# Two more fours on VectorE, and weight work moved from VectorE and TensorE to GpSimd and DMA

## The chip, the core and the metric

The kernel runs on one core of a Trainium2 chip. Its engines are TensorE (PE in the profile; PEld is its weight load), VectorE (DVE), ScalarE (ACT), GpSimd (POOL) and SyncE (SP), each with its own instruction stream, kept in step by semaphores. The metric is the device time of one launch in microseconds (us).

## The reference

Two batches of 2048 rows of 512 features pass through a gated cross attention with 77 text tokens and then through a feed-forward part with simulated 8-bit quantisation.

```python
# in every case below, LN is a layer norm without weights
txt_proj  = einsum('btd,de->bte', textual_features, Ws)        # 2 x 77 x 512
feat_proj = einsum('bfd,de->bfe', LN(x), W)                    # 2 x 2048 x 512
h   = tanh(txt_proj[:, None] + feat_proj[:, :, None] + b)      # 2 x 2048 x 77 x 512
rho = einsum('bftd,d->bft', h, w) + mask
att = softmax(rho)                                             # over the 77 tokens
txt_h = einsum('bft,btd->bfd', att, textual_features)
x = x + tanh(g_xattn) * (tanh(txt_h . Wcw + bcw) * LN(x) + tanh(txt_h . Wcb + bcb))
xq = fake_quant(LN(x))                                         # one scale for the tensor
h  = fake_quant(silu(xq @ wq(w_gate).T) * (xq @ wq(w_up).T))
x  = x + tanh(g_ffn) * (h @ wq(w_down).T)
# wq(w) = clip(round(w / s)) * s with s = max|row| / 127
```

Nearly all of the time is the tanh: 2 x 77 x 512 x 2048 values.

## The kernel before

**Phases and pieces.** A phase is a batch and a chunk of 128 of the 512 columns: eight phases, four per batch (`PHASE_OF`). Within a phase each of the 77 tokens gives a *piece* of 128 x 2048 values, tanh(feature + text bias of this token). TensorE scores a piece (`score`, L1444): it multiplies it with the column of w and adds it into PSUM banks that hold rho of the batch. There are 616 pieces (`PIECES`), 308 per batch, in an order fixed at build time (`PLAN`); p is the place in that order.

**Two ways to a piece.** ScalarE makes most of them by its tanh (L786) into a ring of four slots: its piece a waits until piece a-4 of the ring is scored (`slot_free`). The others are made in *fours*, because tanh(f+a) = 1 - 2/(1+exp(2f)exp(2a)). With E = exp(2f), one exponential per phase on ScalarE (`exp_e`, L769), and c = exp(-2a) per token (`ctab`), the weighted sum over four tokens is a cubic in E over the product of the four (E+c). VectorE makes the denominator d as a polynomial with coefficients `coef` by Horner's rule: three two-input steps of 128x2048 (`x_poly`, L1017 and L1020), then in `x_recip` an addition (L1026) and the reciprocal (L1028). The pieces of four g are then term 0 = 1/d, term 1 = E/d (`x_term`, L1041, VectorE), and terms 2 and 3, one more factor E each, on GpSimd (`pooled_terms`, L657 and L659) while VectorE is in the reciprocal of four g+1. TensorE scores the terms with the numerator's coefficients, which GpSimd computes into `wterm` (`tables`, L608, some 36 small operations a build) and puts in place per four (`slide`, L647). The last four of a batch has its terms 2 and 3 on VectorE (L1047). `GROUPS` says how many fours a phase has: 31 in all. d lies in one of two buffers (`poly[g % 2]`), term 1 in one buffer (`lead`) for all fours, so VectorE's product of four g waits for GpSimd's terms of four g-1 (`tails_done`).

**The order.** `make_plan` is a planner: with costs per step it walks VectorE's work through time, gives each VectorE operation (`X_OPS`) a place p and merges ScalarE's pieces and the terms into `PLAN`. Each engine loops over p; VectorE does at every p first the chores due there and then the operations of the fours. Chores have tables of their own: `MAX0_AT` (row maxima, L925), `BIAS_AT` (the bias of a text chunk, L945, at p = 13, 19, 25), the copy of the product `crow` (L1153, p = 30), `STATS_AT`, `NORM_AT`, `COPY_AT` (batch 1's layer norm: L912, L920, L1052), copies of projected features (`copy_feat`, L876), `RHO_AT`, `SHIFT_AT`, `SUMS_AT` (softmax of batch 0). TensorE has its own: `project_text(e)` at p = 10, 16, 22 (L1367; that at 22 waits for the bias of chunk 2), `project` (L1360), the product for `crow` at p = 27 (L1484), transposes. A feature copy that is the last of a phase lets ScalarE take that phase's exponential 8 places later (`EXP_E_AT`).

**Weights.** Fifteen jobs (`JOBS`: eleven pairs of gate and up rows, four of down rows) load 128 rows from SP, and VectorE quantises them in four steps (`quantise_weights`): row maximum (L1111), its reciprocal (L1115, L1117), scaling (L1122), clipping to bf16 (L1132). TensorE transposes the blocks into PSUM (L1469) and VectorE copies them out (`copy_weights`). `JOB_AT` gives each job its places.

Of the kernel before, what the change touches and what calls it, by code (L numbers as in the profile page):

```python
# [7 lines left out]
def flamingo_gated_block(nc, x, ctx_in, q_mask, g_xattn, g_ffn, Ws, W, w, b, Wcw, bcw, Wcb, bcb,  # L8
# [36 lines left out]
    GROUPS = (3, 4, 4, 4, 4, 4, 4, 4)  # L45
# [9 lines left out]
    TAILS_TO = [g - POOLED_TO[g] for g in range(NG + 1)]  # L55
    KG = -(-T // 32)
# [8 lines left out]
    with stack:  # L65
# [245 lines left out]
        NORM_AT = {172 + 6 * i: i for i in range(BT)}  # L311
# [5 lines left out]
        for ph in range(B * EC):  # L317
            turns = {3: (-17, -9, 16, 26), 4: (10, 22, 34, 52), 5: (20, 30, 40, 50)}.get(ph, (10, 20, 30, 40))
# [21 lines left out]
        MSTD_AT, SD_AT, SCOL_AT = 520, 545, PIECES - 10  # L340
# [7 lines left out]
        def make_plan():  # L348
            step, exp_e, clamp = 1.9, 1.9, 1.25
            poly, recip, prod, pooled = 7.06, 14.16, 2.25, 4.65  # L350
# [30 lines left out]
            for g in range(NG):  # L381
# [1234 lines left out]
```

## Time and profile before

| | us |
|---|---|
| median of three runs | 1245.12 (1244.52 to 1245.41) |
| the profiled execution | 1245.07 |
| its span, first to last instruction | 1243.0 |
| attention part (fours, tanh, scores) | about 49 to 982 |
| ScalarE tanh over 128x2048, 483 of them | 915.9 busy |
| VectorE reciprocals, 31 of them | 401.5 busy |
| GpSimd, all | 347.4 busy |

The profile is one execution. Busy time is the sum of an engine's instruction spans; the chain of waits goes back from the last instruction to what released each step. An idle time is put down to the engine that came last. Idle time of an engine that does not bound the kernel costs nothing by itself. The lines L... are those of the kernel before.

### The profile page before, as it was taken

Reading aid. Unit: us, or ns where it says so; the run is one execution under the profiler, and the core shown is the slowest. Engines: PE = TensorE matmul, PEld = TensorE weight load, DVE = VectorE, ACT = ScalarE, POOL = GpSimd, SP = SyncE. Lnnn points to the kernel's source line nnn. Section 1 sums busy time; section 2 is a strip of 40 time slices with the busy share of each in tenths; the row PEclk is TensorE's granted clock in tenths of the full one; section 3 lists DMA queues with packets and bytes.
Section 4 is the critical chain, followed back from the end, with each engine's and each line's share of the span. In section 5 each row is a group of like instructions: output and inputs, shape, how many; then the busy total and the mean of one; then the engine's idle time right before and its main releaser. Section 6 shows DMA issues by size and latency. Waiting matters only on the chain.

```text
span 1243.0 us, 17281 instructions
## 1 busy us (share of the span) xinstructions
PE 1047.8 (84%) x7117; PEld 326.8 (26%) x7139; DVE 1132.5 (91%) x966; ACT 1118.7 (90%) x741; POOL 347.4 (28%) x245
## 2 busy tenths in 40 slices
PE   7888679887967898689769977987767799999998
PEld 5322112121211221112112211221111464444543
DVE  7699999999999999899899999999999578888767
ACT  4999999999999999999999999999999655554795
POOL 5206963335333333033333332333353200000000
PEclk9999999999999999999999999998999999999999
DMA  7000101100001000000000001000000037532396
GB/s 248 2 17 1 35 17 60 47 31 1 18 26 35 26 1 20 16 1 1 1 18 18 17 18 41 24 25 24 1 1 1 27 86 210 143 88 69 117 354 215
DMA packets 44979, 65.14 MB, mean 52 GB/s; under 512 B 18875, under 2 KB 20939, under 8 KB 44901
## 3 DMA queue, kind: packets, MB, share of 16 engines
q1 hardware_dynamic: 44128, 63.72, 16.5%
q8 instruction: 56, 0.92, 0.3%
q10 hardware_dynamic: 197, 0.32, 0.1%
q14 instruction: 22, 0.18, 0.0%
q0 software_dynamic: 576, 0.01, 0.0%
HBM read 46.20 MB, written 14.16 MB: 49 GB/s over the span
## 4 chain that ended last, share of the span: by engine, by line
ACT 65%; PE 21%; DVE 6%; POOL 5%; issue 3%; DMA 0%; POOLq 0%; ACTq 0%; DVEq 0%
ACT big L786 63%; PE ps L1568 11%; PE ps L1585 6%; POOL aux L608 3%; PE ps L1444 2%; POOL big L657 1%; DVE bn L912 1%; POOL big L659 1%; PE ps L1360 1%; ACT big L769 1%; PE ps L1545 0%; DVE big L1020 0%; DVE big L1304 0%; DVE wgu L920 0%; ACT aux L769 0%
## 5 line engine op out<-in xcount | busy, mean ns | idle before, releaser
L786 ACT ACTIVATE big<-big,atxt 128x2048 f32<-128x2048 f32 x483 | 915.9, 1987 | 0.4 <-PE ps L1444 0.4
L1444 PE MATMUL ps<-big,wslide 128*32 128x512 f32 x3936 | 518.3, 614 | 161.6 <-ACT big L786 158.6
L1028 DVE RECIPROCAL big<-big 128x2048 f32<-128x2048 f32 x31 | 401.5, 12953 | 1.1
L1444 PEld LDWEIGHTS ps<-big,wslide 128*32 128x32 f32 x3936 | 91.5, 110 | 536.0 <-ACT big L786 447.0
L1444 PE MATMUL ps<-big,xflat 128*32 128x512 f32 x992 | 134.2, 614 | 15.7 <-POOL big L657 12.3
L1568 PE MATMUL ps<-aux,wgu 128*128 128x512 bf16 x666 | 146.0, 379 | 0.7
L1360 PE MATMUL ps<-big,aux 128*128 128x512 f32 x256 | 140.4, 638 | 1.5 <-ACT big L698 1.2
L657 POOL TENSOR_TENSOR big<-big 128x2048 f32<-128x2048 f32 x15 | 68.5, 4565 | 225.4 <-DVE big L1026 193.6
L833 ACT ACTIVATE aux<-ps,xflat 128x512 f32<-128x512 f32 x88 | 60.4, 687 | 68.8 <-PE ps L1568 64.0
L1020 DVE SCALAR_TENSOR_TENSOR big<-big,aux 128x2048 f32<-128x2048 f32 x46 | 108.2, 2352 | 1.6
L1568 PEld LDWEIGHTS ps<-aux,wgu 128*128 128x128 bf16 x680 | 66.5, 98 | 80.0 <-DMA aux<-aux 0.2
L1304 DVE SCALAR_TENSOR_TENSOR big<-ps,xflat,aux 128x512 f32<-128x512 f32 x88 | 66.0, 750 | 17.5 <-PE ps L1568 13.3
L1585 PE MATMUL ps<-wd,wgu 128*128 128x512 bf16 x344 | 75.6, 379 | 0.4
L659 POOL TENSOR_TENSOR big<-big 128x2048 f32<-128x2048 f32 x15 | 68.7, 4578 | 1.2
L1360 PEld LDWEIGHTS ps<-big,aux 128*128 128x128 f32 x256 | 39.1, 188 | 98.9 <-issue 97.1
L1307 DVE TENSOR_REDUCE xflat<-big 128x1 f32<-128x512 f32 x88 | 60.4, 686 | 3.0
L657 POOL TENSOR_TENSOR big<-big,wd 128x2048 f32<-128x2048 f32 x7 | 32.0, 4567 | 104.2 <-DVE big L1026 53.0
L657 POOL TENSOR_TENSOR big<-big,aux 128x2048 f32<-128x2048 f32 x7 | 31.9, 4552 | 104.3 <-DVE big L1026 88.4
L1444 PEld LDWEIGHTS ps<-big,xflat 128*32 128x32 f32 x992 | 28.0, 110 | 93.7 <-issue 58.4
L844 ACT ACTIVATE big<-big,gmax 128x1408 int16<-128x1408 f32 x32 | 46.2, 1454 | 3.5 <-DVE gmax L1267 3.5
L1585 PEld LDWEIGHTS ps<-wd,wgu 128*128 128x128 bf16 x352 | 34.4, 98 | 41.3
L647 POOL COPY xflat<-aux 128x16 f32<-128x16 f32 x31 | 11.0, 358 | 114.3 <-PE ps L1444 114.3
(200 smaller groups left out, 921.5 us busy)
## 6 DMA issues: line engine op xcount, KB each, us to landing
aux<-in_x_dram SPq DMA_DIRECT2D x96, 256.0 KB, 2.9
out_dram<-aux SPq DMA_DIRECT2D x32, 256.0 KB, 3.6
hidden_spill<-big SPq DMA_DIRECT2D x6, 768.0 KB, 4.5
big<-hidden_spill SPq DMA_DIRECT2D x6, 768.0 KB, 6.7
wgu<-in_x_dram SPq DMA_DIRECT2D x11, 256.0 KB, 7.4
aux<-in_L_ffn_w_gate_dram SPq DMA_DIRECT2D x11, 256.0 KB, 2.6
aux<-in_L_ffn_w_up_dram SPq DMA_DIRECT2D x11, 256.0 KB, 3.0
aux<-in_L_ffn_w_down_dram SPq DMA_DIRECT2D x4, 704.0 KB, 4.2
```

The source lines that it names most:

```text
L657: nc.gpsimd.tensor_tensor(term(g, 2), term(g, 1), e, ALU.mult).then_inc(pooled_ready, 1)
L659: nc.gpsimd.tensor_tensor(term(g, 3), term(g, 2), e, ALU.mult).then_inc(pooled_ready, 1)
L786: nc.scalar.activation(slot(a), feat[:, ph % 2, :], ACT.Tanh, bias=atxt[:, e, bt * T + t:bt * T + t + 1]).then_inc(tanh_done, 1)
L833: nc.scalar.activation(sg[:, m % 2, :], bank(m % 3), ACT.Silu, scale=sgux[:, i, 0:1])\
L1020: v.scalar_tensor_tensor(d, d, co[k], e, ALU.add, ALU.mult).then_inc(poly_step, 1)
L1028: v.reciprocal(d, d).then_inc(recip_ready, 1)
L1304: v.scalar_tensor_tensor(h_slots[:, rb % SLOTS, i, :], bank(3 + m % 3), sgux[:, i, 1:2], sg[:, m % 2, :], ALU.mult, ALU.mult).then_inc(h_r ...
L1307: v.tensor_reduce(hm[:, m:m + 1], h_slots[:, rb % SLOTS, i, :], AX, ALU.max, apply_absolute_value=True).then_inc(dve_step, 1)
L1360: last = mm(bank(FB[n % 2]), w_sb[:, k, e * P:(e + 1) * P], xnT[:, k, part * 512:(part + 1) * 512], start=(k == 0), stop=(k == EC - 1), sk ...
L1444: last = mm(bank(k)[32 * part:32 * part + 32, :], rows, piece[:, part * 512:(part + 1) * 512], start=opens, stop=True, skip_group_check=True)
L1568: last = mm(bank(3 * g + m % 3), wgu8[:, 2 * k + g, i * P:(i + 1) * P], xqT[:, rb % 2, k, :], start=(k == 0), stop=(k == EC - 1))
L1585: last = mm(bank(n % 6), hq[:, q % 2, i, j * P:(j + 1) * P], wd[:, i, :], start=(i == 0), stop=(i == IC - 1))
```

## The change

- `GROUPS` becomes (3, 4, 4, 4, 5, 4, 5, 4): 33 fours, so 475 pieces through the ring in place of 483.
- The denominator is now built by its factors, d = (E+c1), then times (E+c0), (E+c2) and (E+c3), with the four values straight from `ctab`; `coef` and the table operations for it go. The first factor E+c1, the *base*, is made by GpSimd (`base(g+2)`, behind the pair of products of four g). For the first four of a phase and for four 1 (`OPENER`) VectorE makes it. VectorE's last factor stands in `x_recip`, where the addition was.
- Scaling of the weights (step 2) moves to GpSimd (`scale_weights`, behind the base). A job is now bound to a four (`JOB_G`): VectorE does the steps 0 and 1 just ahead of `x_recip`, the last step just behind the reciprocal.
- The transposes of weights leave TensorE and VectorE: SP issues a DMA transpose from `wq_sb` into `wgu` or `wd`.
- Batch 1's rows are normalised every 5 places and not 6, and the projection for phase 4 stands at earlier places, so its exponential goes from p = 300 to p = 285.
- The planner's costs follow: a first four 2.45 more, polynomial 4.72, reciprocal 15.22 with 2.0 more for a four that has a job. `SD_AT` goes from 545 to 578.

The diff, cut to what the text speaks of:

```diff
-    GROUPS = (3, 4, 4, 4, 4, 4, 4, 4)
+    GROUPS = (3, 4, 4, 4, 5, 4, 5, 4)
...
+    OPENER = [g == GROUP0[PHASE_OF[g]] or g == 1 for g in range(NG)]
+    OPENERS_TO = [sum(OPENER[:g]) for g in range(NG + 1)]
...
-        NORM_AT = {172 + 6 * i: i for i in range(BT)}
+        NORM_AT = {172 + 5 * i: i for i in range(BT)}
...
-            turns = {3: (-17, -9, 16, 26), 4: (10, 22, 34, 52), 5: (20, 30, 40, 50)}.get(ph, (10, 20, 30, 40))
+            turns = {3: (-17, -9, 16, 26), 4: (7, 17, 26, 37), 5: (20, 30, 40, 50)}.get(ph, (10, 20, 30, 40))
...
-        JOB_AT = (50, 66, 100, 268, 290, 390, 406, 422, 438, 454, 470, 486, 502, 518, 532)
-        QUANT_AT = {at + k: (job, k) for job, at in enumerate(JOB_AT) for k in range(4)}
-        WT_AT = {at + 3 + BEHIND + h: (job, h) for job, at in enumerate(JOB_AT) for h in range(2)}
-        WCOPY_AT = {later(at + 4 + BEHIND): job for job, at in enumerate(JOB_AT)}
+        JOB_G = (4, 5, 6, 11, 12, 13, 19, 20, 21, 22, 23, 24, 25, 26, 27)
+        WT_PARTS = [1 if kind == "d" else 2 for kind, _ in JOBS]
...
-            step, exp_e, clamp = 1.9, 1.9, 1.25
-            poly, recip, prod, pooled = 7.06, 14.16, 2.25, 4.65
+            step, exp_e, clamp = 1.9, 1.9, 2.45
+            poly, recip, prod, pooled = 4.72, 15.22, 2.25, 4.65
...
-                ops.append((run(recip), "recip", g))
+                ops.append((run(recip + (2.0 if g in JOB_G else 0.0)), "recip", g))
+                if g in JOB_G:
+                    free += 0.8
...
+        QUANT_AT = {}
+        for job, g in enumerate(JOB_G):
+            at = {k: p for p, k, n in X_OPS if n == g and k in ("poly", "recip")}
+            QUANT_AT.setdefault(at["recip"] + 1, []).append((job, 3))
...
+        def c_of(g, i):
+            ph = PHASE_OF[g]
+            t = 4 * (g - GROUP0[ph]) + i
+            return ctab[:, ph % EC, ph // EC, t:t + 1]
...
+            def transpose_weights(job):
+                kind, row = JOBS[job]
+                cols = slice(row * P, (row + 1) * P)
+                if kind == "d":
+                    tails_done(sp, GROUP0[EC] - 1)
+                    sp.dma_start_transpose(wd[:, :, cols], wq_sb[:, 0:I]).then_inc(wq_copied, 16)
+                else:
+                    sp.wait_ge(first_done, 1)
+                    for g in range(2):
+                        sp.dma_start_transpose(wgu8[:, g::2, cols], wq_sb[:, g * D:(g + 1) * D]).then_inc(wq_copied, 16)
...
+                for job, step in QUANT_AT.get(p, ()):
+                    if step == 3:
+                        sp.wait_ge(wq_ready, job + 1)
+                        transpose_weights(job)
+                        if job + 1 < NJOB:
+                            weight_in(job + 1)
...
-                tt(co[:, :, 3, :], sm[:, :, :, 0], sm[:, :, :, 1], ALU.add)
-                tt(co[:, :, 0, :], pr[:, :, :, 0], pr[:, :, :, 1], ALU.mult)
-                tt(co[:, :, 2, :], sm[:, :, :, 0], sm[:, :, :, 1], ALU.mult)
-                tt(co[:, :, 2, :], co[:, :, 2, :], pr[:, :, :, 0], ALU.add)
-                tt(co[:, :, 2, :], co[:, :, 2, :], pr[:, :, :, 1], ALU.add)
-                tt(co[:, :, 1, :], w[:, :, 0, :, 0, 0], w[:, :, 0, :, 1, 0], ALU.add)
...
-                pool.wait_ge(poly_step, 4 * (g + 1) + 4)
+                pool.wait_ge(poly_step, 3 * (g + 2))
...
+            def base(g):
+
+                ph = PHASE_OF[g]
+                pool.wait_ge(ctab_ready, 1 if ph == 0 else 2)
+                pool.wait_ge(e_ready, ph + 1)
+                pool.wait_ge(poly_step, 3 * g)
+                if g >= 2:
+                    pool.wait_ge(lead_ready, g - 1)
+                    tails_done(pool, g - 2)
+                    pool.wait_ge(scored, POS[g - 2, 2] + 1)
+                nc.gpsimd.tensor_scalar(poly[g % 2], E_HOME[ph], 1.0, c_of(g, 1), ALU.mult, ALU.add).then_inc(base_ready, 1)
+
+            def scale_weights(job):
+                kind, _ = JOBS[job]
+                part = I if kind == "d" else D
+                pool.wait_ge(wt_step, 4 * job + 3)
+                for c in range(WT_PARTS[job]):
+                    row_part = wstage[:, c * part:(c + 1) * part]
+                    last = nc.gpsimd.tensor_scalar(row_part, row_part, wsc[:, 2 + c:3 + c], MAGIC, ALU.mult, ALU.add)
+                last.then_inc(wt_step, 1)
...
+                if g + 2 < NG and not OPENER[g + 2]:
+                    base(g + 2)
+                if g + 1 in JOB_G:
+                    scale_weights(JOB_G.index(g + 1))
...
             def x_poly(g):
 
                 ph = PHASE_OF[g]
-                j = g - GROUP0[ph]
                 e, d = E_HOME[ph], poly[g % 2]
                 if g == GROUP0[ph]:
                     dve.wait_ge(e_raw, ph + 1)
                     v.tensor_scalar(e, e, math.exp(-2 * LIMIT), math.exp(2 * LIMIT), ALU.max, ALU.min).then_inc(e_ready, 1)
                 dve.wait_ge(e_ready, ph + 1)
-                dve.wait_ge(coef_ready, ph + 1)
-                if g >= 2:
-                    dve.wait_ge(scored, POS[g - 2, 2] + 1)
-                    tails_done(dve, g - 2)
-                co = [coef[:, ph, m, j:j + 1] for m in range(4)]
-                v.scalar_tensor_tensor(d, e, co[3], e, ALU.add, ALU.mult).then_inc(poly_step, 1)
-                for k in (2, 1):
-                    dve.wait_ge(poly_step, 4 * g + 3 - k)
-                    v.scalar_tensor_tensor(d, d, co[k], e, ALU.add, ALU.mult).then_inc(poly_step, 1)
+                dve.wait_ge(ctab_ready, 1 if ph == 0 else 2)
+                if OPENER[g]:
+                    if g >= 2:
+                        dve.wait_ge(scored, POS[g - 2, 2] + 1)
+                        tails_done(dve, g - 2)
+                    v.tensor_scalar(d, e, c_of(g, 1), None, ALU.add).then_inc(base_first, 1)
+                    dve.wait_ge(base_first, OPENERS_TO[g] + 1)
+                else:
+                    dve.wait_ge(base_ready, g + 1 - OPENERS_TO[g])
+                for n, i in enumerate((0, 2)):
+                    if n:
+                        dve.wait_ge(poly_step, 3 * g + n)
+                    v.scalar_tensor_tensor(d, e, c_of(g, i), d, ALU.add, ALU.mult).then_inc(poly_step, 1)
 
             def x_recip(g):
-                d, ph = poly[g % 2], PHASE_OF[g]
-                j = g - GROUP0[ph]
-                dve.wait_ge(poly_step, 4 * g + 3)
-                v.tensor_scalar(d, d, coef[:, ph, 0, j:j + 1], None, ALU.add).then_inc(poly_step, 1)
-                dve.wait_ge(poly_step, 4 * g + 4)
+                d = poly[g % 2]
+                dve.wait_ge(poly_step, 3 * g + 2)
+                v.scalar_tensor_tensor(d, E_HOME[PHASE_OF[g]], c_of(g, 3), d, ALU.add, ALU.mult).then_inc(poly_step, 1)
+                dve.wait_ge(poly_step, 3 * g + 3)
                 v.reciprocal(d, d).then_inc(recip_ready, 1)
...
-                elif step == 2:
-                    dve.wait_ge(wt_step, lead + 3)
-                    for c in range(parts):
-                        row_part = wstage[:, c * part:(c + 1) * part]
-                        last = v.tensor_scalar(row_part, row_part, wsc[:, 2 + c:3 + c], MAGIC, ALU.mult, ALU.add)
-                    last.then_inc(wt_step, 1)
                 else:
                     dve.wait_ge(wt_step, lead + 4)
                     if job:
-                        dve.wait_ge(wq_transposed, job)
+                        dve.wait_ge(wq_copied, 16 * sum(WT_PARTS[:job]))
...
-            def copy_weights(job):
-                kind, row = JOBS[job]
-                cols = slice(row * P, (row + 1) * P)
-                dve.wait_ge(wq_transposed, job + 1)
-                if kind == "d":
-                    tails_done(dve, GROUP0[EC] - 1)
-                    move(wd[:, 0:8, cols], bankb(WB[0]).rearrange("p (j c) -> p j c", j=8))
-                    move(wd[:, 8:IC, cols], bankb(WB[1])[:, 0:(IC - 8) * P]
-                         .rearrange("p (j c) -> p j c", j=IC - 8)).then_inc(wq_copied, 1)
-                else:
...
+                            if g in JOB_G:
+                                quantise_weights(JOB_G.index(g), 0)
+                                quantise_weights(JOB_G.index(g), 1)
...
-            def transpose_weights(job, half):
-                kind, _ = JOBS[job]
-                if half == 0:
```

## Rows read from the trace of the kernel before

**Rows 1.** The page's first part: each engine's busy time and share of the span.

```profile
PE 1047.8 (84%) x7117; PEld 326.8 (26%) x7139; DVE 1132.5 (91%) x966; ACT 1118.7 (90%) x741; POOL 347.4 (28%) x245
```

**Rows 2.** Chain in order of time, three ScalarE pieces: start, length (us), engine, line.

```profile
...
248.88 1.80 ACT big L769
...
501.91 1.80 ACT big L769
...
862.79 119.44 ACT big L786 x63
...
```

**Rows 3.** Timeline of VectorE, 913 to 985 us: start, length, line, operation, [idle before].

```profile
...
913.96 2.29 DVE L1041 TENSOR_TENSOR big<-big,aux 128x2048 f32<-128x2048 f32 x1
...
923.32 1.29 DVE L1026 TENSOR_SCALAR big<-big,aux 128x2048 f32<-128x2048 f32 x1
...
937.69 2.29 DVE L1041 TENSOR_TENSOR big<-big,aux 128x2048 f32<-128x2048 f32 x1
...
983.48 1.41 DVE L1234 TENSOR_SCALAR big<-ps,negm 128x512 f32<-128x512 f32 x2 [14.00 <-PE ps L1444]
...
```

**Rows 4.** Instruction groups of VectorE: busy us, mean ns of one, idle before.

```profile
...
L1122 DVE TENSOR_SCALAR aux<-aux,wsc 128x512 f32<-128x512 f32 x22 | 9.7, 482 | 0.3
...
L876 DVE TENSOR_SCALAR wgu<-ps 128x1024 bf16<-128x1024 bf16 x11 | 7.4, 675 | 4.5 <-PE ps L1469 4.5
...
```

**Rows 5.** Timeline of VectorE, 69 to 480 us.

```profile
...
69.10 0.37 DVE L945 TENSOR_SCALAR atxt<-ps,cols 128x154 f32<-128x154 f32 x1
...
71.29 12.95 DVE L1028 RECIPROCAL big<-big 128x2048 f32<-128x2048 f32 x1
...
89.10 0.48 DVE L1153 COPY crow<-ps 128x308 f32<-128x308 f32 x1 [1.06 <-PE ps L1484]
...
103.00 12.95 DVE L1028 RECIPROCAL big<-big 128x2048 f32<-128x2048 f32 x1
...
177.39 2.28 DVE L1041 TENSOR_TENSOR big<-big,wd 128x2048 f32<-128x2048 f32 x1
...
203.73 1.20 DVE L1111 TENSOR_REDUCE wsc<-aux 128x2 f32<-128x1024 f32 x1
...
206.97 0.69 DVE L912 BATCH_NORM_STATS2 bn<-aux 128x6 f32<-128x512 f32 x1
...
248.02 12.95 DVE L1028 RECIPROCAL big<-big 128x2048 f32<-128x2048 f32 x1
...
344.11 0.63 DVE L876 TENSOR_SCALAR big<-ps 128x512 f32<-128x512 f32 x1
...
478.41 12.95 DVE L1028 RECIPROCAL big<-big 128x2048 f32<-128x2048 f32 x1
...
```

**Rows 6.** Timeline of TensorE, 77 to 90 us.

```profile
...
77.07 1.32 PE L1367 MATMUL ps<-aux,big 128*128 128x154 f32 x8
...
86.69 2.37 PE L1484 MATMUL ps<-aux 128*128 128x154 f32 x16
...
```

**Rows 7.** Busy time per stretch (clock follows POOL), then ScalarE's timeline.

```profile
...
173.00:175.00 2.00, 2.00 (x14) 0.34 (x7) 1.75 (x2) 1.60 (x2) 2.00 (x1) 0.50 0.00 0
...
174.93 26.61 ACT L786 ACTIVATE big<-big,atxt 128x2048 f32<-128x2048 f32 x14 [0.40 <-PE ps L1444]
...
```

**Rows 8.** Timeline of GpSimd, 118 to 172 us.

```profile
...
118.83 0.53 POOL L608 TENSOR_TENSOR aux<-ctab,cpair 128x12 f32<-128x12 f32 x2
...
128.24 4.48 POOL L608 TENSOR_TENSOR aux<-aux,bcast 128x12 f32<-128x12 f32 x4
...
166.92 4.55 POOL L657 TENSOR_TENSOR big<-big 128x2048 f32<-128x2048 f32 x1
...
```

**Rows 9.** Instruction groups of GpSimd: one input, two inputs.

```profile
...
L659 POOL TENSOR_TENSOR big<-big 128x2048 f32<-128x2048 f32 x15 | 68.7, 4578 | 1.2
...
L587 POOL COPY aux<-cols 128x1024 f32<-128x1024 f32 x1 | 1.0, 1036 | 0.0
...
```

**Rows 10.** DMA issues: queue, kind, count, median us from issue to landing.

```profile
...
aux<-aux SPq DMA_TRANSPOSE x28, 2.4
...
```

More of the change, by code:

```diff
@@ L242, in flamingo_gated_block @@
         prod_ready = sem("prod_ready")
+        base_ready = sem("base_ready")
+        base_first = sem("base_first")
         tanh_done = sem("tanh_done")
@@ L339, in flamingo_gated_block @@
         SUMS_AT = {PER_B + at: (0, c) for c, at in enumerate((46, 52, 78, 84))}
-        MSTD_AT, SD_AT, SCOL_AT = 520, 545, PIECES - 10
+        MSTD_AT, SD_AT, SCOL_AT = 520, 578, PIECES - 10
         EXP_E_AT = {13: 0}
@@ L636, in tables @@
                     for i in range(2):
-                        tt(w[:, :, 0, :, q, i], co[:, :, 0, :], ones, ALU.mult)
+                        tt(w[:, :, 0, :, q, i], pr[:, :, :, 0], pr[:, :, :, 1], ALU.mult)
                 for e in range(e0, e1):
@@ L1182, in _ @@
                         copy_feat(f)
-                if p in WCOPY_AT:
-                    copy_weights(WCOPY_AT[p])
-                if p in QUANT_AT:
-                    quantise_weights(*QUANT_AT[p])
+                for job, step in QUANT_AT.get(p, ()):
+                    quantise_weights(job, step)
                 if p in RHO_AT:
@@ L1211, in _ @@
                 if p == SD_AT:
+                    dve.wait_ge(wq_ready, NJOB)
                     v.tensor_copy(sd_bc, sd[:, :].unsqueeze(2).to_broadcast([P, EC, P])).then_inc(sd_spread, 1)
@@ L1454, in transpose_scores @@
                 last.then_inc(rho_transposed, 1)
-            def transpose_weights(job, half):
-                kind, _ = JOBS[job]
-                if half == 0:
-                    pe.wait_ge(wq_ready, job + 1)
-                    if job:
-                        pe.wait_ge(wq_copied, job)
-                    else:
-                        pe.wait_ge(atxt_ready, EC)
-                if kind == "d":
-                    chunks = [(c // 8, (c % 8) * P, c * P) for c in range(IC)]
-                else:
-                    chunks = [(0, (2 * k + g) * P, g * D + k * P) for k in range(EC) for g in range(2)]
-                for bk, col, src in chunks[4:] if half else chunks[:4]:
-                    last = nc.tensor.transpose(bankb(WB[bk])[:, col:col + P], wq_sb[:, src:src + P], identb[:, :])
-                if half:
-                    last.then_inc(wq_transposed, 1)
             for p in range(PIECES):
@@ L1511, in _ @@
             pe.wait_ge(scol_ready, 1)
-            pe.wait_ge(wq_copied, NJOB)
+            pe.wait_ge(wq_copied, 16 * sum(WT_PARTS))
             pe.wait_ge(feat_ready, len(FEATS))
@@ L1535, in _ @@
             pe.wait_ge(alpha_ready, 1)
-            pe.wait_ge(wq_copied, IC + EC)
             def first_rows(t):
```

14 lines of the change are left out of this document (3 added, 11 removed).

## The prediction

> **What bounds the kernel now.** Read first the busy line of the page [rows 1]: in a span of 1243.0 us VectorE and ScalarE are both at nine tenths, TensorE below, GpSimd at 28%. The chain in order of time [rows 2] says which one sets the end. Up to 982.2 us it is ScalarE's tanh over 128x2048 (L786), in runs without a gap: the last run is 63 pieces in 119.44 us, so a piece costs **1.896 us** end to end. Then come the softmax tail and the feed-forward part, which the diff leaves alone. So the attention part ends when ScalarE has done its pieces, as long as nothing makes it wait. VectorE makes the other pieces, in fours: 31 reciprocals. A four without chores starts every 937.69-913.96 = 23.73 us [rows 3]: a product and three two-input steps 9.4, one addition 1.3, reciprocal 13. VectorE stands for 14.0 us at the end, until TensorE has the last scores [rows 3]. The two engines are close to parity, and where VectorE is late for a thing that ScalarE or TensorE needs at once, ScalarE's ring (four slots, four pieces, 7.6 us) is all the cover there is.
>
> **The gain by totals.** NG goes from 31 to 33, so ScalarE has 475 ring pieces and not 483: 8 x 1.896 = **-15.2 us**. VectorE gets 2 x 23.73 = +47.5; in the 24 groups that are no opener the addition leaves (1.3 each [rows 3]; the step in its old place is one of the three): -31; scaling of the gate and up weights -9.7 and copying them out of PSUM -7.4 [rows 4], some 7 more for the four down jobs. About -8. By totals everything fits and the kernel would take 1230. The order of the work says otherwise. I evaluated `make_plan` with the old and the new constants (arithmetic of the code: it gives the order, and no time here is from it) and walked the three early places where the order changes, with durations of the trace.
>
> **Place 1: a text bias behind the first reciprocal.** With the new constants recip(0) falls on p=18 and not 19. The bias of text chunk 2 (due at p=19, run at 69.10) and a feature copy, which the trace has ahead of the reciprocal at 71.29 [rows 5], now come behind it. The reciprocal is sooner by these two (0.9) and runs 70.4 to 83.35; the bias is done at 83.75. TensorE, at p=22, waits for this bias before `project_text(3)`, which it ran at 77.07 [rows 6]. It stands for 6.7 us; ScalarE's four slots are full at 83.6. From `project_text(3)` to the end of the crow product took 77.07 to 89.06 [rows 6], of which 11.4 is work at full clock. After 3.4 us of standing at 168 to 171.5 TensorE was granted 0.50 (1.2 of 2.4 GHz) over 173 to 175 [rows 7]; I count half clock for 3.5 us here too, which adds 1.75. Crow product done: 83.75+11.4+1.75 = 96.9 and not 89.06. VectorE copies it (89.10) and gets from there to reciprocal 1 in 103.00-89.10 = 13.9 [rows 5], less one row maximum that now comes later, 13.3: **reciprocal 1 at 110.2 and not 103.0**.
>
> **Place 2: GpSimd's tables.** Behind reciprocal 1 GpSimd forms products (0,2) and (0,3), then tables for phases 1 to 3, products of group 1, tables of batch 1, products of group 2. From reciprocal 1 to the end of (2,2) at 171.5 it has no rest: 68.5 us [rows 5, 8]. A table operation takes 0.31 alone (two in 0.53 and a gap at 118.83), and over 1 when VectorE runs two-input steps beside it (four in 4.48 at 128.24) [rows 8]. The change takes six operations out of each build, 12 x 0.31 = -3.7, and puts one base in. **The base** (one-input, 128x2048, GpSimd) is in no row. Near rows: a one-input copy of 128x1024 in 1.036, so 2.1 for twice that, and a two-input product at 4.57 [rows 9]. I take 2.2, as the form is nearest to the copy, and keep 1.9 to 4.6 for the range. The Trainium skill's page "GPSIMD Engine Reference", section "3. Performance versus the Vector engine", has bodies of up to two operations bound by the port at 1.03 cycles per element at 1.2 GHz; an estimate from that page is 1.8 us. Chain: 68.5-3.7+2.2 = 67.0, so (2,2) is there at 110.2+67.0 = 177.2, and (2,3) at 181.8. TensorE now wants (2,2) behind the 54th ring piece of ScalarE, where it stood behind the 60th: 11.4 us sooner, and it comes 5.7 later. In the trace ScalarE had already run out of slots there, for 0.40 us at 174.93 [rows 7].
>
> **Place 3: VectorE up to the exponential of phase 2.** Its product (3,1) waits for (2,3); the base of group 4, next on GpSimd, takes the port first: 181.8+2.2 = 184.0 (177.39 before [rows 5]). From there to reciprocal 6 the trace has 248.02-177.39 = 70.6 [rows 5]. Less three additions (3.9), two statistics, a feature copy and a weight copy (0.6 each, 2.4), plus 3.0 of weight steps (a whole job is 203.73 to 206.97, 3.2, of which first steps 1.6 and last step 0.7 stay [rows 5]; here three first, two last, for one whole): 67.3. Reciprocal 6: 251.3 to 264.25. The last feature copy for phase 2 came ahead of it; now, at p=126, it comes behind it (recip(6) moves from p=132 to 123), after a statistic and a last weight step: 264.25+0.6+0.7+0.6 = **266.2**. ScalarE's exponential of phase 2 waits for this copy. It ran at 248.88 [rows 2] and is now two pieces sooner in the order: 245.1 with no new wait. So ScalarE has lost **21.1 us** by then. In which parts, at the three places, does not matter: the copy fixes it.
>
> **After that** the loss is neither won back nor much increased. From reciprocal 6 to the end of reciprocal 14 VectorE took 478.41+12.95-248.02 = 243.3 [rows 5]; less six additions 7.8, an idle 1.2 and a whole job 3.2, plus weight steps 7.6, three statistics 1.8 and two feature copies 1.2, it needs 241.7 to the copy for phase 4's exponential: 493.0. ScalarE gets there without new waits at 501.91-15x1.896-1.3 = 472.2 [rows 2], the 1.3 being a wait before phase 3's exponential that the trace has (a copy behind a reciprocal, at 344.11 [rows 5]) and the new order has not. Loss 20.8: no more. So the closer normalisation and the sooner exponential of phase 4 cost nothing and give nothing. In batch 1 the same count puts the copies for phases 5 and 7 1 us behind and 3 us ahead of ScalarE: +0.9. Sum: -15.2-1.3+21.1+0.9 = **+5.5 us**.
>
> **What I cost at nothing.** Transposes of weights by DMA: 26, behind SP's waits for `wq_ready`; the next job needs them a group (over 22 us) later, and such a transfer lands in 2.4 us in the feed-forward part [rows 10]. The loads of weights and of x tiles queue behind them on SP and have a group's time too. TensorE gives up 15 jobs of small transposes and is not the bound. The last weight step waits for GpSimd's scaling: a pair of products 9.3, base 2.2, scaling some 1.5 at the copy's rate [rows 9] end with the reciprocal of 12.95. If the base is slow, this cover goes first.
>
> **Rivals.** (a) *The tables run free*, the one that ends on the other side. If VectorE's changed steps leave GpSimd its 0.31 per operation, a build takes 11 us and not 20; then the reciprocals set the pace, (2,2) comes about 15 us sooner, and the time is 1236. It is faster by over 2.5 us from a chain of under 59 us in place of 67. For it: operations at 0.31 are in the trace. Against: the stretched ones are too, and VectorE's steps beside them stay two-input. The Trainium skill's page "SBUF — State Buffer", section "SBUF: two separate sides", calls the shared port pair an exclusive lock that the first to start holds for its whole instruction. By that rule the tables stay stretched, and the trace agrees (four in 4.48 us). (b) *The bias costs nothing*: reciprocal 1 starts at 102.4, the loss is 13.3, the time 1243. Against: 83.75 is past 77.07. (c) *The base is slow.* It starts 9.4 us into a reciprocal of 12.95, so it fits up to 3.5. At the product's 4.57 it holds the port against product (g,1) for 1.0 us in nine groups, and scaling at that rate ends 3.5 late in 15 jobs: 9+53 = 62 us, 1313. At 3.5 only the scaling is late, by 1.5 each: 1273. By the lock rule above such an overlap blocks VectorE in full; no row has a long one-input operation beside a two-input step. (d) That the fours bring ScalarE nothing, as VectorE is behind, is my forecast itself.
>
> **How the numbers follow.** The profiled execution took 1245.07 with its span of 1243.0, the median of three runs is 1245.12, so the sum goes on either: 1245.1+5.5 = **1251**. Its own range is 1245 to 1258 (clock at place 1, -1.7; tables, 4 either way; base up to 3.0). Chances: forecast 0.55, (a) 0.14, (b) 0.15, (c) 0.16. About 0.2%, 2.5 us, is what a measurement can tell from no change. Slower: 0.47 of the forecast and all of (c), 0.63; within: 0.08 of the forecast and 0.09 of (b), 0.17; faster: (a) and the rest of (b), 0.20. The range reaches from 1236, half of (a), to 1275, the milder half of (c).
>
> **What would show it.** Right: TensorE standing 6.7 us before `project_text(3)`; reciprocal 1 near 110; ScalarE's tanh idle for 10 us or more, put down to TensorE; its exponential of phase 2 near 266, put down to VectorE's copy. Wrong: reciprocal 1 before 104 (b); (2,2) before 168 (a); a base over 3.5 us, with VectorE idle before its products (c). If the tanh runs without idle time and VectorE ends before 965, the gain by totals stands: 1230.

## The result and the profile after

The changed kernel takes **1258.01 us** in the median (1257.11 to 1258.72), the kernel before beside it 1245.26 (1244.52 to 1246.05). The ratio is 1.0101 with a 95% interval of [1.0089, 1.0113]. It is slower by 12.8 us; the forecast was slower by 5.5. The profiled execution has a span of 1255.3 us. The lines L... of this part are those of the changed kernel: L831 is ScalarE's tanh, L814 its exponential, L1068 and L1073 VectorE's factors, L1075 the reciprocal, L1088 and L1094 the products of a four on VectorE, L921 a copy of features, L1475 the scores, L677 and L679 GpSimd's products, L691 its bases, L634 its tables, L990 VectorE's text biases, L1182 its copy of `crow`, L1109 its copies of batch 0's scores, L1398 and L1498 TensorE's products for the text and for `crow`, L1391 its projection of features. In the experiments the numbers are shifted by the lines that an edit adds (L833 in bias_first is the tanh L831; L788 in the kernel before with two lines more is its tanh L786).

The page's first part, and the group of the ring pieces (busy us, mean ns, idle before):

```profile
PE 1039.2 (83%) x7007; PEld 323.2 (26%) x7007; DVE 1128.7 (90%) x913; ACT 1104.4 (88%) x733; POOL 429.6 (34%) x283
...
L831 ACT ACTIVATE big<-big,atxt 128x2048 f32<-128x2048 f32 x475 | 901.2, 1987 | 23.8 <-PE ps L1475 23.8
```

Against [rows 1], ScalarE and VectorE are each busy for less, in a span that is 12 us longer. The work has gone as planned; standing time has come in. ScalarE's timeline gives every stop of its tanh and of its exponentials ([rows 7] has a stop of the kernel before, [rows 2] its exponentials); columns are start, length, line, operation, count, [idle before and who ended it]:

```profile
88.77 11.47 ACT L831 ACTIVATE big<-big,atxt 128x2048 f32<-128x2048 f32 x6 [4.82 <-PE ps L1475]
148.87 24.72 ACT L831 ACTIVATE big<-big,atxt 128x2048 f32<-128x2048 f32 x13 [4.99 <-PE ps L1475]
179.65 20.93 ACT L831 ACTIVATE big<-big,atxt 128x2048 f32<-128x2048 f32 x11 [6.06 <-PE ps L1475]
204.10 60.83 ACT L831 ACTIVATE big<-big,atxt 128x2048 f32<-128x2048 f32 x32 [3.52 <-PE ps L1475]
...
264.98 1.91 ACT L814 ACTIVATE big<-big 128x2048 f32<-128x2048 f32 x1
...
494.53 1.91 ACT L814 ACTIVATE big<-big 128x2048 f32<-128x2048 f32 x1 [0.54 <-DVE big L921]
...
544.41 17.15 ACT L831 ACTIVATE big<-big,atxt 128x2048 f32<-128x2048 f32 x9 [4.43 <-PE ps L1475]
...
634.58 1.91 ACT L814 ACTIVATE aux<-big 128x2048 f32<-128x2048 f32 x1 [0.24 <-DVE big L921]
...
854.39 1.91 ACT L814 ACTIVATE aux<-big 128x2048 f32<-128x2048 f32 x1 [3.26 <-DVE big L921]
...
958.42 36.06 ACT L831 ACTIVATE big<-big,atxt 128x2048 f32<-128x2048 f32 x19
```

The tanh ends at 994.48, where it ended at 982.2 before: 12.3 us later, the whole of what the two spans differ by. The first four stops make 4.82+4.99+6.06+3.52 = 19.4 us, the later four 0.54+4.43+0.24+3.26 = **8.5 us**. These 27.9, less the 1.7 that the kernel before has (0.40 and 1.33) and less the 15.2 of the eight pieces, are 11.0 of the 12.3; the tanh also starts 0.4 later, and the last 0.9 was not followed up. The forecast had 21.1 for the loss up to phase 2 and 0.9 for what follows. So the reader has two things to test: whether the three early places are what costs the 19.4, and where the 8.5 come from.

**The early places.** VectorE's timeline (it answers to [rows 5]):

```profile
70.78 12.95 DVE L1075 RECIPROCAL big<-big 128x2048 f32<-128x2048 f32 x1
83.65 0.28 DVE L990 TENSOR_SCALAR atxt<-ps,cols 128x154 f32<-128x154 f32 x1
...
96.86 0.48 DVE L1182 COPY crow<-ps 128x308 f32<-128x308 f32 x1 [2.60 <-PE ps L1498]
...
110.18 12.95 DVE L1075 RECIPROCAL big<-big 128x2048 f32<-128x2048 f32 x1
...
180.80 2.29 DVE L1088 TENSOR_TENSOR big<-big,wd 128x2048 f32<-128x2048 f32 x1 [5.90 <-POOL big L679]
185.08 4.74 DVE L1068 SCALAR_TENSOR_TENSOR big<-wd,ctab,big 128x2048 f32<-128x2048 f32 x2 [1.98 <-POOL big L691]
...
250.18 12.95 DVE L1075 RECIPROCAL big<-big 128x2048 f32<-128x2048 f32 x1
...
264.26 0.68 DVE L921 TENSOR_SCALAR big<-ps 128x512 f32<-128x512 f32 x1
```

TensorE's timeline at place 1, and its busy time and granted clock in one stretch (us, busy, clock, DMA share, GB/s), beside [rows 6] and [rows 7]:

```profile
84.07 2.39 PE L1398 MATMUL ps<-aux,big 128*128 128x154 f32 x8 [6.58 <-DVE atxt L990]
```

```profile
84.00:86.00 2.00, 1.93 (x7) 0.50 0.00 0
```

GpSimd's timeline at places 2 and 3 (beside [rows 8]):

```profile
119.85 1.97 POOL L691 TENSOR_SCALAR big<-big,ctab 128x2048 f32<-128x2048 f32 x1 [0.30 <-POOL big L679]
...
128.42 0.23 POOL L634 TENSOR_TENSOR aux<-ctab,bcast 128x15 f32<-128x15 f32 x1
128.74 2.48 POOL L634 TENSOR_TENSOR aux<-ctab,cpair 128x15 f32<-128x15 f32 x2
...
149.81 5.03 POOL L634 TENSOR_TENSOR cpair<-ctab 128x20 f32<-128x20 f32 x4
...
171.55 4.50 POOL L677 TENSOR_TENSOR big<-big 128x2048 f32<-128x2048 f32 x1
...
180.97 3.98 POOL L691 TENSOR_SCALAR big<-wd,ctab 128x2048 f32<-128x2048 f32 x1 [0.30 <-POOL big L679]
```

TensorE stands for the bias, its clock falls to 0.50 (1.2 of 2.4 GHz) behind that stop, reciprocal 1 starts at 110.18, and the second table build holds GpSimd from 149.81 to 171.4, so that the products (2,2) come at 171.55.

**The batch boundary**, where the rest begins: VectorE, then TensorE.

```profile
503.87 4.69 DVE L1094 TENSOR_TENSOR big<-big,wd 128x2048 f32<-128x2048 f32 x2 [7.18 <-PE ps L1475]
...
538.11 2.06 DVE L1109 TENSOR_SCALAR big<-ps,negm 128x512 f32<-128x512 f32 x3
...
663.70 0.17 DVE L921 TENSOR_SCALAR sgu<-wsc 128x2 f32<-128x2 f32 x1 [1.90 <-POOL aux L699]
...
679.51 0.69 DVE L921 TENSOR_SCALAR big<-ps 128x512 f32<-128x512 f32 x1 [3.39 <-PE ps L1391]
```

```profile
498.39 1.07 PE L1475 MATMUL ps<-big,wslide 128*32 128x512 f32 x8 [3.27 <-ACT big L831]
500.28 1.94 PE L1475 MATMUL ps<-big,wslide 128*32 128x512 f32 x8 [0.82 <-ACT big L831]
501.99 1.80 PE L1475 MATMUL ps<-big,xflat 128*32 128x512 f32 x8
...
539.00 3.64 PE L1475 MATMUL ps<-big,xflat 128*32 128x512 f32 x16 [5.48 <-DVE big L1109]
```

Term 2 of group 14, which VectorE makes (L1094), goes into the buffer of term 0, which TensorE has still to score (p=287; the row at 501.99). Ahead of that TensorE wants the pieces p=285 and 286, and these stand in ScalarE's order behind the exponential of phase 4, which the change puts at p=285. It waits for a copy that VectorE makes behind reciprocal 14. So VectorE waits 7.18 us for work that waited for VectorE. In the kernel before, the exponential was at p=300, behind that term (p=295), and the same pair of products ran without a wait:

```profile
497.96 4.69 DVE L1047 TENSOR_TENSOR big<-big,wd 128x2048 f32<-128x2048 f32 x2
```

### The profile page after: what moved, and what is told of

Its sections match the earlier page's. It is cut to its first block, busy times and chain, and to the rows that moved or that the text cites. A ratio compares the mean times of both kernels' runs of the same rounds, so it can differ in the third digit from the quotient of the medians.

```text
span 1255.3 us, 17096 instructions
## 1 busy us (share of the span) xinstructions
PE 1039.2 (83%) x7007; PEld 323.2 (26%) x7007; DVE 1128.7 (90%) x913; ACT 1104.4 (88%) x733; POOL 429.6 (34%) x283
## 4 chain that ended last, share of the span: by engine, by line
ACT 39%; DVE 24%; PE 21%; POOL 10%; issue 5%; DMA 0%; POOLq 0%; ACTq 0%; DVEq 0%
ACT big L831 38%; PE ps L1579 12%; DVE big L1075 7%; PE ps L1596 6%; DVE big L1068 5%; DVE big L1073 3%; POOL big L679 3%; POOL big L677 3%; POOL aux L634 2%; PE ps L1475 1%; DVE big L1088 1%; DVE bn L957 1%; POOL big L691 1%; DVE wsc L1158 1%; DVE big L921 1%
## 5 line engine op out<-in xcount | busy, mean ns | idle before, releaser
L831 ACT ACTIVATE big<-big,atxt 128x2048 f32<-128x2048 f32 x475 | 901.2, 1987 | 23.8 <-PE ps L1475 23.8
L1475 PE MATMUL ps<-big,wslide 128*32 128x512 f32 x3872 | 508.0, 613 | 159.2 <-ACT big L831 157.5
L1075 DVE RECIPROCAL big<-big 128x2048 f32<-128x2048 f32 x33 | 427.4, 12953 | 1.1
L1475 PEld LDWEIGHTS ps<-big,wslide 128*32 128x32 f32 x3872 | 91.3, 110 | 541.7 <-ACT big L831 444.4
L1475 PE MATMUL ps<-big,xflat 128*32 128x512 f32 x1056 | 145.6, 625 | 32.1 <-POOL big L677 25.0
L677 POOL TENSOR_TENSOR big<-big 128x2048 f32<-128x2048 f32 x17 | 77.6, 4563 | 215.7 <-DVE big L1073 207.1
L1391 PE MATMUL ps<-big,aux 128*128 128x512 f32 x256 | 141.7, 643 | 2.1 <-ACT big L743 1.2
L1068 DVE SCALAR_TENSOR_TENSOR big<-big,ctab 128x2048 f32<-128x2048 f32 x34 | 79.9, 2350 | 0.8
L679 POOL TENSOR_TENSOR big<-big 128x2048 f32<-128x2048 f32 x17 | 77.7, 4573 | 1.3
L677 POOL TENSOR_TENSOR big<-big,wd 128x2048 f32<-128x2048 f32 x7 | 32.0, 4575 | 104.1 <-DVE big L1073 79.8
L1391 PEld LDWEIGHTS ps<-big,aux 128*128 128x128 f32 x256 | 39.8, 191 | 98.3 <-issue 94.9
L1475 PEld LDWEIGHTS ps<-big,xflat 128*32 128x32 f32 x1056 | 30.8, 112 | 120.9 <-issue 79.1
L677 POOL TENSOR_TENSOR big<-big,aux 128x2048 f32<-128x2048 f32 x7 | 32.0, 4566 | 85.1 <-DVE big L1073 74.8
L1088 DVE TENSOR_TENSOR big<-big 128x2048 f32<-128x2048 f32 x17 | 38.9, 2286 | 1.5 <-POOL big L679 1.1
```

What stands on the lines that cost most here:

```text
L677: nc.gpsimd.tensor_tensor(term(g, 2), term(g, 1), e, ALU.mult).then_inc(pooled_ready, 1)
L679: nc.gpsimd.tensor_tensor(term(g, 3), term(g, 2), e, ALU.mult).then_inc(pooled_ready, 1)
L831: nc.scalar.activation(slot(a), feat[:, ph % 2, :], ACT.Tanh, bias=atxt[:, e, bt * T + t:bt * T + t + 1]).then_inc(tanh_done, 1)
L1068: v.scalar_tensor_tensor(d, e, c_of(g, i), d, ALU.add, ALU.mult).then_inc(poly_step, 1)
L1075: v.reciprocal(d, d).then_inc(recip_ready, 1)
L1391: last = mm(bank(FB[n % 2]), w_sb[:, k, e * P:(e + 1) * P], xnT[:, k, part * 512:(part + 1) * 512], start=(k == 0), stop=(k == EC - 1), sk ...
```

## Experiments

All times are medians; ratios are against the kernel before, run beside each (1245.1 to 1245.5 us).

### Place 1: the bias ahead of reciprocal 0

```diff
         PLAN, X_OPS = make_plan()
+        LATER = {('recip', 0): 19}
+        X_OPS = [(LATER.get((k, g), p), k, g) for p, k, g in X_OPS]
```

> The changed kernel with reciprocal 0 moved from p=18 back to p=19, so that the bias of text chunk 2 and one feature copy stand ahead of it on VectorE. Theory (places 1 to 3 are a chain, each four behind the last): TensorE's wait of 6.6 us before project_text(3) and ScalarE's idle 4.82 us at 88.77 are gone, reciprocal 1 starts near 102.4 and not 110.18, the exponential of phase 2 near 257 and not 264.98; 7.8 us off 1258, 1250. Rival (VectorE's total work is the bound and the gaps of ScalarE are only its echo, or GpSimd's tables set the pace whatever comes before them): the gaps move to a later place, 1257 to 1258.

Measured: **1249.09**, ratio 1.0032 [1.0019, 1.0044]. ScalarE's timeline:

```profile
140.78 24.71 ACT L833 ACTIVATE big<-big,atxt 128x2048 f32<-128x2048 f32 x13 [2.24 <-PE ps L1477]
172.06 20.94 ACT L833 ACTIVATE big<-big,atxt 128x2048 f32<-128x2048 f32 x11 [6.56 <-PE ps L1477]
...
257.21 1.91 ACT L816 ACTIVATE big<-big 128x2048 f32<-128x2048 f32 x1 [0.37 <-DVE big L923]
```

The stop at 88.77 is gone, the one behind it falls from 4.99 to 2.24, and the exponential of phase 2 comes at 257.21. A 0.3 us bias behind a 13 us reciprocal costs 8.9 us at the end. (The edit also puts one feature copy of 0.68 us back ahead of the reciprocal; what TensorE waits for at 84.07 is the bias, L990.) The gaps did not move elsewhere, so the rival falls.

The same thing the other way round, one line of the change put into the kernel before:

```diff
         PLAN, X_OPS = make_plan()
+        LATER = {('recip', 0): 18}
+        X_OPS = [(LATER.get((k, g), p), k, g) for p, k, g in X_OPS]
```

> The kernel before with one thing of the change alone: reciprocal 0 at p=18 and not 19, ahead of the bias of text chunk 2. Theory (place 1 costs by itself): TensorE stands 6.7 us before project_text(3), reciprocal 1 starts near 110 and not 103.0, the products (2,2) come 7 us later and ScalarE loses 7 us in its tanh that nothing gives back: 1252. Rival (the bias costs nothing, as VectorE has room behind it): 1245.

Measured: **1253.44**, ratio 1.0067 [1.0054, 1.0080], 8.0 us. TensorE stands 6.57 us for the bias, and ScalarE's timeline has:

```profile
88.47 11.47 ACT L788 ACTIVATE big<-big,atxt 128x2048 f32<-128x2048 f32 x6 [5.24 <-PE ps L1446]
...
182.75 73.94 ACT L788 ACTIVATE big<-big,atxt 128x2048 f32<-128x2048 f32 x39 [3.21 <-PE ps L1446]
```

With the old tables, the old denominator and 31 fours the bias costs nearly the same. It needs no part of the change but its place.

### Place 2: the tables of batch 1 built later

```diff
-                if g == 1:
+                if g == 13:
                     tables(1, 0, EC)
```

> The changed kernel with the tables of batch 1 built by GpSimd behind the products of group 13 and not behind those of group 1. Theory (the second table build, 149.81 to 171.4, holds up the products of group 2 by 9.6 us and through T1(3) and the base of group 4 VectorE by 8.0 us): (2,2) starts at 162 and not 171.55, T1(3) at 175, reciprocal 4 at 186, ScalarE's idle 6.06 at 179.65 is gone and that at 204.10 is under 2 us; exponential of phase 2 at 257; 1250. Rival (the bias alone is the cause and the tables are hidden behind reciprocals): 1257 to 1258. Rival (the table build at its new place collides with the batch boundary): gap of ScalarE at 544 grows, over 1258.

Measured: **1249.03**, ratio 1.0033 [1.0020, 1.0045]. GpSimd, then ScalarE:

```profile
162.20 4.57 POOL L677 TENSOR_TENSOR big<-big 128x2048 f32<-128x2048 f32 x1 [9.74 <-DVE big L1073]
...
486.77 2.30 POOL L634 TENSOR_TENSOR aux<-aux,cpair 128x20 f32<-128x20 f32 x1
```

```profile
149.13 106.13 ACT L831 ACTIVATE big<-big,atxt 128x2048 f32<-128x2048 f32 x56 [5.11 <-PE ps L1475]
257.27 1.91 ACT L814 ACTIVATE big<-big 128x2048 f32<-128x2048 f32 x1 [2.01 <-DVE big L921]
```

(2,2) starts at 162.20, and now waits for VectorE's last factor and not for GpSimd; ScalarE's stops at 179 and 204 are gone; what is left is 2.01 before the exponential. The two places are worth 8.9 and 9.0 us by themselves. Behind group 13, where GpSimd has no products to form for group 14, no engine's wait is put down to the build.

### The boundary and phase 7

First the copies of batch 0's scores alone:

```diff
         PLAN, X_OPS = make_plan()
+        LATER = {('poly', 16): 311}
+        X_OPS = [(LATER.get((k, g), p), k, g) for p, k, g in X_OPS]
```

> The changed kernel with the two-input steps of group 16 moved from p=307 to p=311, so that VectorE copies the scores of batch 0 out of PSUM ahead of them. Theory (ScalarE's idle 4.43 us at 544.41 is TensorE waiting 5.48 for these copies, which came 4.6 us late behind the steps): the gap is gone; VectorE's own waits on TensorE in batch 1 (3.4 and 0.6) shrink by the same, and the wait of the exponential of phase 7 (3.26) stays or grows by 0.4; 1254. Rival (phase 7's copy is set by VectorE alone, which gains nothing here): its wait grows to 7.7 and the time stays at 1258.

Measured: **1258.16**, ratio 1.0103 [1.0089, 1.0116]: nothing. ScalarE:

```profile
550.78 36.08 ACT L833 ACTIVATE big<-big,atxt 128x2048 f32<-128x2048 f32 x19 [1.72 <-PE ps L1477]
...
634.46 1.91 ACT L816 ACTIVATE aux<-big 128x2048 f32<-128x2048 f32 x1 [3.22 <-DVE big L923]
...
854.26 1.91 ACT L816 ACTIVATE aux<-big 128x2048 f32<-128x2048 f32 x1 [3.25 <-DVE big L923]
```

The stop of 4.43 is gone and 1.72+3.22 has taken its place; the exponential of phase 7 is at 854.26 where it was at 854.39. My theory fell and its rival held in the time, with the wait before phase 5 and not before phase 7. That fits VectorE setting the pace in this stretch, with ScalarE only stopping in another place. So the next run takes away a wait of VectorE:

```diff
         PLAN, X_OPS = make_plan()
+        EXP_E_AT = {290 if ph == 4 else p: ph for p, ph in EXP_E_AT.items()}
```

> The changed kernel with the exponential of phase 4 at p=290 and not 285 in ScalarE's order, behind the pieces that TensorE takes ahead of the first term of group 14 (p=287). Theory (the sooner exponential holds TensorE, and so VectorE's second term of group 14, which waits 7.18 us for it at 503.87; VectorE then comes late to the copy of phase 7): this wait falls to about 2.8, and the exponentials of phases 5 and 7 and the boundary lose about 4 less; 1254. Rival (the sooner exponential costs and gives nothing, as forecast; VectorE's total sets phase 7): 1258.

Measured: **1254.03**, ratio 1.0072 [1.0060, 1.0085]. VectorE, then ScalarE:

```profile
500.17 4.69 DVE L1095 TENSOR_TENSOR big<-big,wd 128x2048 f32<-128x2048 f32 x2 [3.13 <-PE ps L1476]
```

```profile
631.19 1.91 ACT L815 ACTIVATE aux<-big 128x2048 f32<-128x2048 f32 x1 [1.48 <-DVE big L922]
...
850.99 1.91 ACT L815 ACTIVATE aux<-big 128x2048 f32<-128x2048 f32 x1 [3.24 <-DVE big L922]
```

VectorE's wait falls from 7.18 to 3.13, 4.05 less, and the kernel is 4.0 faster. The sooner exponential by itself costs that.

### The fours and the bases

With 31 fours in the changed kernel:

```diff
-    GROUPS = (3, 4, 4, 4, 5, 4, 5, 4)
+    GROUPS = (3, 4, 4, 4, 4, 4, 4, 4)
...
-        JOB_G = (4, 5, 6, 11, 12, 13, 19, 20, 21, 22, 23, 24, 25, 26, 27)
+        JOB_G = (4, 5, 6, 11, 12, 13, 18, 19, 20, 21, 22, 23, 24, 25, 26)
```

> The changed kernel with GROUPS of the kernel before (31 fours) and the weight jobs on groups 18 to 26 in batch 1; up to group 18 its order is that of the changed kernel. Theory (ScalarE sets the end, with the early loss the same): eight pieces more on ScalarE, 15.2, less the 3.3 that it now waits for VectorE in phase 7: 1270. Rival (VectorE is the bound, the two fours more bring nothing): 1258 or less.

Measured: **1267.91**, ratio 1.0184 [1.0170, 1.0198], 9.9 us over the changed kernel. VectorE's wait at the end grows from 14.36 to 46.10 us; ScalarE's waits before the exponentials of phases 5 and 7 are gone.

The two fours more do bring time: 15.2 on ScalarE, of which 0.24+3.26 goes back into waits for VectorE. That leaves 11.7, and 10.6 when the 1.1 is taken off by which the profiled execution with 31 fours was sooner at the exponential of phase 4 (493.41 and not 494.53). The two profiled spans differ by 10.8 (1266.1 and 1255.3), the medians by 9.9.

With the first factors of all fours on VectorE:

```diff
-    OPENER = [g == GROUP0[PHASE_OF[g]] or g == 1 for g in range(NG)]
+    OPENER = [True for g in range(NG)]
```

> The changed kernel with the first factors of all fours left on VectorE (the 24 bases on GpSimd gone, scaling still there). Theory (VectorE's count sets the exponentials of phases 4 and 7, and the base costs GpSimd 2.0 in the open only in the chain of phases 1 and 2): up to phase 2 the two cancel (four additions +5.2, one base of GpSimd's chain -2.0, the wait of 1.98 for a base -2.0), from there 1.3 per four on VectorE, some 18 fours up to the exponential of phase 7 less some waits that it has anyway: 1273. Rival (the addition has room on VectorE, which stands 14 us at the end, and GpSimd's chain is the cause): 1254 to 1259.

Measured: **1273.47**, ratio 1.0228 [1.0214, 1.0242]. ScalarE's exponential of phase 2 comes at 264.73, as in the changed kernel (264.98), that of phase 4 at 499.54 and of phase 7 at 868.13. So the base on GpSimd is worth 15.5 us, all of it behind phase 2.

### All together

The moves of places 1 and 2 and of the scores, and reciprocal 27 behind the last feature copy of phase 7:

```diff
+        LATER = {('recip', 0): 19, ('poly', 16): 311, ('recip', 27): 511}
+        X_OPS = [(LATER.get((k, g), p), k, g) for p, k, g in X_OPS]
...
-                if g == 1:
+                if g == 13:
                     tables(1, 0, EC)
```

> The three moves together (bias ahead of reciprocal 0, tables of batch 1 behind group 13, scores of batch 0 copied ahead of group 16's steps) and reciprocal 27 moved from p=509 to p=511, so that the last feature copy of phase 7 comes ahead of it. Theory: the gains add, 7.8 + 8.0 + 4 + 3.3 off 1258: 1235, faster than the kernel before; ScalarE idle in its tanh under 6 us in all, exponential of phase 2 near 249, last tanh done near 971. Rival (VectorE becomes the bound by its total): VectorE ends its last four later than ScalarE, whose gaps come back in batch 1, 1242 to 1246.

Measured: **1240.87**, ratio 0.9966 [0.9954, 0.9979]. That lies between the theory (1235) and its rival (1242 to 1246). The exponential of phase 2 is at 249.28, as expected: the two early places add. The 7.3 us that the scores and reciprocal 27 were to bring did not come, as the 17.1 us off the changed kernel are no more than 8.9 and 9.0 together. VectorE still waits 7.30 at the boundary, and ScalarE 3.22 before phase 5. The stop before phase 7 is gone, but two of 1.39 and 0.96 behind 880 are new.

The same with the exponential of phase 4 at p=290:

```diff
+        EXP_E_AT = {290 if ph == 4 else p: ph for p, ph in EXP_E_AT.items()}
         LATER = {('recip', 0): 19, ('poly', 16): 311, ('recip', 27): 511}
```

> The three moves and reciprocal 27's as in all_three (1240.9), and with them the exponential of phase 4 at p=290. Theory: VectorE is 4.4 us sooner behind the batch boundary, the waits of ScalarE at 535 (1.72) and before the exponential of phase 5 (3.22) go, the last tanh ends some 4 us sooner: 1237. Rival: VectorE's end of batch 1 binds anyway, 1241.

Measured: **1240.87**, ratio 0.9965 [0.9953, 0.9978]. No gain, the rival's time; VectorE's timeline says why:

```profile
484.56 4.69 DVE L1097 TENSOR_TENSOR big<-big,wd 128x2048 f32<-128x2048 f32 x2 [3.11 <-PE ps L1478]
...
517.68 2.07 DVE L1112 TENSOR_SCALAR big<-ps,negm 128x512 f32<-128x512 f32 x3 [3.38 <-PE ps L1478]
```

Of the 4.2 us that VectorE no longer stands at the first row, 3.38 comes back at the second: with the steps of group 16 behind them, the copies of the scores wait for TensorE. The last run drops that move, and it puts reciprocal 21 ahead of the feature copy for which VectorE waits 3.39 at 679.51 above:

```diff
+        EXP_E_AT = {290 if ph == 4 else p: ph for p, ph in EXP_E_AT.items()}
+        LATER = {('recip', 0): 19, ('recip', 27): 511, ('recip', 21): 403}
+        X_OPS = [(LATER.get((k, g), p), k, g) for p, k, g in X_OPS]
...
-                if g == 1:
+                if g == 13:
                     tables(1, 0, EC)
```

> The changed kernel with the bias ahead of reciprocal 0, the tables of batch 1 behind group 13, reciprocal 27 at p=511, the exponential of phase 4 at p=290, and reciprocal 21 at p=403, ahead of a feature copy for which VectorE stands 3.4 us; the scores of batch 0 are copied where the changed kernel copies them (behind group 16's steps), as ahead of them VectorE stood 3.38 us for TensorE. Theory (from phase 4 on VectorE's waits set the end): 6 us less of them than in all_exp4_later, of which ScalarE can use what it still waits (some 4): 1237. Rival (ScalarE's own pieces bind by then): 1241.

Measured: **1236.36** (1236.23 to 1236.71), ratio 0.9930 [0.9916, 0.9944]: faster than the kernel before by 8.8 us and than the changed one by 21.6. ScalarE's stops up to the last tanh:

```profile
141.23 45.54 ACT L834 ACTIVATE big<-big,atxt 128x2048 f32<-128x2048 f32 x24 [2.64 <-PE ps L1478]
188.00 60.83 ACT L834 ACTIVATE big<-big,atxt 128x2048 f32<-128x2048 f32 x32 [1.23 <-PE ps L1478]
249.34 1.91 ACT L817 ACTIVATE big<-big 128x2048 f32<-128x2048 f32 x1 [0.50 <-DVE big L924]
...
614.95 1.91 ACT L817 ACTIVATE aux<-big 128x2048 f32<-128x2048 f32 x1 [1.47 <-DVE big L924]
...
```

With two more of 1.39 and 0.95 behind 880 they sum to 8.2 us where the changed kernel has 27.9. The work on each engine is the same; only its order differs. Most of what was gained over all_exp4_later fits the scores left where they were, as VectorE's 3.38 there is gone. Reciprocal 21's move shifts a wait rather than taking it away: the 3.39 goes, but the next feature copy waits 2.92 (at 704.46) where it waited 0.61. The two were not run apart.

## Why the prediction was right, and where it was wrong

**The time.** 1258.01 lies inside the range and on the side forecast, but the loss is 12.8 us and not 5.5. The range says little for the forecast: it is 39 us wide because of rivals (a) and (c), of which neither came.

**Place 1 was right** in each number: TensorE stood 6.58 (forecast 6.7), the granted clock was 0.50 behind it, the crow product was copied at 96.86 (96.9), reciprocal 1 started at 110.18 (110.2). Two experiments, one on each kernel, show its price at the end: 8.9 and 8.0 us.

**Place 2 was right**: (2,2) ended at 171.55+4.50 = 176.1 (177.2) and (2,3) at 180.7 (181.8); the tables stayed stretched. Rival (a) is refuted by the row at 128.74, where two operations take 2.48 us, and by the tables_late run: taking the build away brings (2,2) 9.4 us sooner.

**Place 3 came out within 1.3 us, by another order.** I had the base of group 4 ahead of the product (3,1). The product went first (180.80); the base started 0.17 us later, took 3.98 in place of 1.98, and VectorE then waited 1.98 for it. By the Trainium skill's page "SBUF — State Buffer", section "SBUF: two separate sides", the first of the two to start holds the shared port pair for its whole instruction and the other waits; the 2.0 us longer base agrees with that, as the product had 183.09-180.97 = 2.1 us left. The copy for phase 2 ended at 264.94 (266.2) and the exponential ran at 264.98, but without a wait for the copy: ScalarE's last piece ended at 264.93, as its stops for TensorE had already cost it as much. So "the copy fixes it" is not what the row shows; the two came to the same moment.

**The terms by totals were right.** The wait of 1.3 before the exponential of phase 3 is gone. That the eight ring pieces are worth their 15.2 as long as VectorE is on time fits the run with 31 fours (10.6 by this count, 10.8 between the spans).

**The base was right**: 1.98 alone (estimate 2.2), and a pair of gate and up scalings 1.37 (1.5). Rival (c), which needed over 3.5, is refuted, as 23 of the 24 bases took 1.97 to 2.00 and only the one of place 3 took 3.98. The estimate from the Trainium skill's page "GPSIMD Engine Reference", section "3. Performance versus the Vector engine", was 1.8, and the trace's 1.98 is near it. Rival (b) is refuted by 110.18.

**The step that failed** is the last: "After that the loss is neither won back nor much increased", and in it "the closer normalisation and the sooner exponential of phase 4 cost nothing and give nothing" and "the copies for phases 5 and 7 1 us behind and 3 us ahead of ScalarE". In the sum it is the term +0.9, and the stops measured there are 8.5. The copy for phase 7 was behind: ScalarE had waited 4.43+0.24+3.26 = 7.9 us for it and on the way to it. I counted VectorE's operations in that stretch and took the exponential's new place on ScalarE as free, without asking which of VectorE's own operations wait for a score that stands behind it. VectorE stood 13.2 us between 494 and 854, over half of it (7.18) at one instruction. Taking 4.05 of that away, by the exponential's place alone, gave 4.0 us at the end. In the early places I had followed every waiter; here I took VectorE by its sum alone. What is left in that run, 1.48+3.24 before the exponentials of phases 5 and 7, stands beside VectorE's other waits (3.13, 1.91 and 3.38), which my count had not either. The last run leaves the first two (3.14 and 1.91) and only shifts the third, so what each costs is not shown. The stop before phase 7 has to do with an order too: its copy (853.67) comes just behind reciprocal 27 (839.70 to 852.65), and with the reciprocal behind the copy, as in all_three, that stop is gone; what this is worth at the end is not shown either. The closer normalisation was not tried by itself.

The stop of 4.43 at the boundary, which the timeline puts down to TensorE and the copies of the scores, was no cause of its own: without it the kernel takes as long.

## What to carry to other kernels

When a plan changes, check for each long instruction (here the reciprocals) which small things now stand behind it, and follow each to the engine that waits: one bias of 0.3 us cost 8 us. When an operation is moved sooner on one engine, look up what stands behind it in that engine's order and which engine needs that next; it may be the one that feeds the moved operation. Where two engines are near parity, a stop on one can be the echo of a wait on the other: before mending the place where the stop shows, take away a wait on the engine that is behind and see whether the end moves.

## What had not been expected of the hardware

A one-input operation on GpSimd is as quick as its copy rate would have it (128x2048 in 1.98 us, a scaling of 128x512 in 0.70), but beside VectorE's two-input product it took 3.98. A table operation of 0.25 us took 2.3 beside VectorE's two-input steps and not beside its reciprocals, so here the cost of small work on GpSimd depended on what VectorE ran at that moment more than on its size. The transposes of weights by DMA landed in 2.5 us (22 of gate and up rows) and 3.5 (4 of down rows), and no wait of VectorE, TensorE or ScalarE in the attention part was put down to them.
